# Two-layer feature interaction: VectorE instead of GpSimd subtracts the rounded squares, first in each step

### Which function is being tuned?

```python
def _cin_layer(x0, hidden, W, b, n_fields, h_prev):
    Wr = W.reshape(W.shape[0], n_fields, h_prev)
    z = jnp.einsum('ofh,bef,beh->boe', Wr, x0, hidden) + b[:, None]
    return jax.nn.relu(z)
x0 = jnp.transpose(x, (0, 2, 1))
z1 = _cin_layer(x0, x0, W1, b1, F, F)          # 128 outputs
direct1, nxt = (z1[:, :H1, :], z1[:, H1:, :])  # 64 + 64
hidden1 = jnp.transpose(nxt, (0, 2, 1))
z2 = _cin_layer(x0, hidden1, W2, b2, F, H1)    # 64 outputs
out = jnp.concatenate([direct1, z2], axis=1)
return jnp.sum(out, axis=-1)
```

### Which lines change?

The function `square_rests` and its call move from GpSimd's program to VectorE's: the same subtraction on the same tiles with the same semaphores. On VectorE it is called first in each step, ahead of the two layer-1 products. For GpSimd the call stood first in its step, ahead of the step's `low` tiles. The calls cover steps 4 to 63.

```diff
--- before.py
+++ after.py
@@ -431,16 +431,6 @@
             split_weights(3)
             help1(5)
 
-            def square_rests(k):
-
-                n = k - 2 * FIRST_SQ
-                if n < 0 or 2 * k >= NQ:
-                    return
-                pool.wait_ge(squares_made, 2 * FIRST_SQ + n + 1)
-                nc.gpsimd.tensor_tensor(squares[0:SQ, :], whole_squares[0:SQ, :],
-                                        squares[0:SQ, :].bitcast(fp32),
-                                        ALU.subtract).then_inc(squares_lo_made, 1)
-
             def rest(q, a):
                 t = (q - WHOLE) * NA + a
                 pool.wait_ge(hi_made, t + 1)
@@ -463,7 +453,6 @@
 
             help2(1)
             for k in range(FIRST_K - 1, LAST_K + 2):
-                square_rests(k)
                 for a in range(NA + 1):
                     if a == 2 and k >= FIRST_K:
                         for g in part2(k - 1, 3):
@@ -533,6 +522,16 @@
                     dve.wait_ge(turned, c // GRP)
                 nc.vector.reduce_sum(sums2[:, c % GRP, :], relus[:, :].rearrange("p (b e) -> p b e", e=E),
                                      AX_X).then_inc(reduced2, 1)
+
+            def square_rests(k):
+
+                n = k - 2 * FIRST_SQ
+                if n < 0 or 2 * k >= NQ:
+                    return
+                dve.wait_ge(squares_made, 2 * FIRST_SQ + n + 1)
+                nc.vector.tensor_tensor(squares[0:SQ, :], whole_squares[0:SQ, :],
+                                        squares[0:SQ, :].bitcast(fp32),
+                                        ALU.subtract).then_inc(squares_lo_made, 1)
 
 
             dve.wait_ge(first_rows, 16)
@@ -570,6 +569,7 @@
                 for g in part2(FIRST_K - 1, j):
                     group2(g)
             for k in range(FIRST_K, LAST_K + 2):
+                square_rests(k)
                 if 2 * k < NQ:
                     group1(2 * k)
                     group1(2 * k + 1)
```

### Where does the old version spend its time?

The page is one execution under the profiler, slowest core; times in us unless marked ns, Lnnn a source line. Parts: engine busy times, 40 slices in busy tenths (PEclk is TensorE's granted clock), DMA queues, the critical chain, the costliest instruction groups (busy, mean ns, idle before and its releaser), DMA issues.

```text
span 1652.0 us, 19906 instructions
## 1 busy us (share of the span) xinstructions
PE 1639.0 (99%) x7204; PEld 868.8 (53%) x7204; DVE 1565.0 (95%) x464; ACT 1173.0 (71%) x1318; POOL 1555.8 (94%) x706
## 2 busy tenths in 40 slices
PE   8999999999999999999999999999999999999998
PEld 3445545555455455455555554554555545545542
DVE  5799999999999999999999999999999999999977
ACT  2577776777777777767777777777677777777752
POOL 3699999999999999999999999999999999999984
PEclk9999999999999999999999999999999999999999
DMA  8786567676567665676665676656767667766433
GB/s 208 188 191 155 137 154 178 148 164 149 141 166 172 162 152 140 154 178 148 163 150 141 169 172 160 154 138 153 177 149 163 150 144 166 172 160 154 114 77 79
DMA packets 78083, 255.67 MB, mean 155 GB/s; under 512 B 14496, under 2 KB 15648, under 8 KB 77856
## 3 DMA queue, kind: packets, MB, share of 16 engines
q1 hardware_dynamic: 77840, 254.34, 64.8%
q10 hardware_dynamic: 144, 0.07, 0.0%
HBM read 136.38 MB, written 0.52 MB: 83 GB/s over the span
## 4 chain that ended last, share of the span: by engine, by line
PE 97%; DVE 1%; ACT 1%; POOL 1%; issue 0%; DMA 0%; ACTq 0%
PE z L683 54%; PE z L653 26%; PE z L662 13%; PE z L638 2%; PE z L615 2%; DVE pairs L501 1%; POOL low L447 1%; PE coarse_ps L595 0%; ACT high L810 0%; DMA x_fine<-xT 0%; PE z L603 0%; ACT h_base L821 0%; DVE pairs L520 0%; ACT pairs L768 0%; ACT coarse_ps L787 0%
## 5 line engine op out<-in xcount | busy, mean ns | idle before, releaser
L447 POOL TENSOR_TENSOR low<-pairs,high 128x1024 fp32r<-128x1024 f32 x488 | 1156.3, 2391 | 32.8 <-ACT high L810 32.8
L520 DVE TENSOR_TENSOR pairs<-x_fine,coarse_ps 128x3072 f32<-128x3072 f32 (+1 forms) x256 | 977.7, 3860 | 9.0 <-PE z L683 8.6
L683 PE MATMUL z<-pairs,w 128*64 128x512 f32 x4096 | 895.4, 595 | 0.7 <-DVE pairs L520 0.7
L810 ACT ACTIVATE high<-pairs 128x1024 fp32r<-128x1024 f32 x488 | 501.5, 1053 | 284.1 <-DVE pairs L501 180.0
L683 PEld LDWEIGHTS z<-pairs,w 128*64 128x64 f32 x4096 | 289.1, 137 | 574.4 <-issue 572.1
L501 DVE TENSOR_TENSOR pairs<-x_fine,coarse_ps 128x4096 f32<-128x4096 f32 (+1 forms) x124 | 545.7, 4402 | 44.2 <-PE z L662 40.7
L653 PE MATMUL z<-high,w_lo 128*128 128x512 f32 x976 | 380.5, 390 | 0.0
L653 PE MATMUL z<-high,w_hi 128*128 128x512 f32 x976 | 380.5, 390 | 0.0
L461 POOL TENSOR_TENSOR pairs<-x_fine,h_coarse 128x1024 f32<-128x1024 f32 x125 | 298.4, 2387 | 15.1 <-DMA h_coarse<-h_base 9.2
L800 ACT ACTIVATE coarse_ps<-h_coarse 128x1024 f32<-128x1024 f32 x217 | 220.9, 1018 | 75.3 <-DMA h_coarse<-h_base 62.4
L662 PE MATMUL z<-low,w_hi 128*128 128x512 f32 x976 | 242.0, 390 | 2.7 <-POOL low L447 2.7
(11 more groups left out here) (38 smaller groups left out, 262.8 us busy)
## 6 DMA issues: line engine op xcount, KB each, us to landing
h_coarse<-h_base SPq DMA_DIRECT2D x434, 256.0 KB, 4.4
x_coarse<-xT SPq DMA_DIRECT2D x252, 256.0 KB, 6.9
x_fine<-xT SPq DMA_DIRECT2D x128, 256.0 KB, 7.1
x_fine<-xT SPq DMA_DIRECT2D x64, 512.0 KB, 6.7
pairs<-h_base SPq DMA_DIRECT2D x14, 256.0 KB, 5.1
pairs<-w1t SPq DMA_DIRECT2D x8, 256.0 KB, 10.2
w<-w2t SPq DMA_DIRECT2D x1, 1024.0 KB, 7.0
y<-y_sb SPq DMA_DIRECT2D x8, 64.0 KB
```

Source lines behind the costliest of these rows:

```text
L447: nc.gpsimd.tensor_tensor(low1[:, q % PAIRS1, a], pairs1[:, q % PAIRS1, a], high1[:, t % HIGHS].bitcast(fp32), ALU.subtract).then_inc(lo_m ...
L520: nc.vector.tensor_tensor(products2(g)[:, 0:n], x_fine[:, c % FINE, 0:n], spread(s, n), ALU.mult).then_inc(pairs_made, 1)
L683: mm = nc.tensor.matmul(z2[F * h:F * h + F, c % 2], w2[:, NA * b + a, :], products2(g)[:, a, h * HALF:(h + 1) * HALF], start=(b == 0 and a ...
L810: nc.scalar.activation(high1[:, t % HIGHS], pairs1[:, q % PAIRS1, a], ACT.Copy).then_inc(hi_made, 1)
```

### What were the times without the change?

| | us |
|---|---|
| time, median of 3 runs | 1653.87 (1653.51 to 1654.09) |
| time of the profiled execution | 1653.83 |
| its span | 1652.0 |
| TensorE (PE) busy | 1639.0 (99%) |
| VectorE (DVE) busy | 1565.0 (95%) |
| GpSimd (POOL) busy | 1555.8 (94%) |
| ScalarE (ACT) busy | 1173.0 (71%) |
| the rests of the squares on GpSimd, 32x512, 60 of them | 76.3, 1.272 each |
| VectorE products of layer 1, 128x4096, in most steps two | 4.42 each |

### What did the forecast say?

TensorE was taken to bound the kernel; the rests fit VectorE's room, adding nothing to TensorE's path and removing nothing, less 0.3 us counted at the start: 1653.6 us, 8 times in 10 between 1650.8 and 1657.5 us.

### What happened to the run time?

About level: a run takes 0.45% more time than it did.

Over 20 executions each, the time went from a median of 1653.31 us (1651.88 to 1654.09) to 1664.01 us (1655.04 to 1703.15). The kernel before stays within 2.2 us; the changed one takes 1655.0 to 1655.7 us in 9 of its 20 executions and 1662.8 to 1703.2 us in the other 11. The ratio of the times is 1.0045 (95% interval 1.0027 to 1.0063); it leaves out the five executions that took over 1.5% longer than the shortest, so the median of all is the better picture of what a user gets: 10.7 us slower, and up to 48 us between one execution and another.

What follows compares the result with a forecast made beforehand.

Steps and rivals of the forecast that it cites:

- TensorE bounds the kernel, and relieving GpSimd gives nothing back: TensorE busy 1639.0 of 1652.0 us, waiting 2.7 us for GpSimd's `low`; of that 0.3 us counted as gain.
- VectorE has 0.78 us of room in a step and the rest fits, with 0.18 us to spare: Step's head: VectorE's second layer-1 product waits for TensorE's buffer, could start 0.78 us earlier; a 0.6 us rest fits.
- ScalarE's squares are in time: Ahead of the rest: ScalarE's rounded squares end at 835.29, half a microsecond before VectorE's first product starts at 835.81.
- The rest costs 0.6 us, priced by a reduce of 512 elements: Rest on VectorE: put at 0.6 us from the reduce, which lasts 0.68 us and delays the next product 0.59.
- The term of 36 us: All the rests on VectorE at 0.6 us each: 36 us in all, inside VectorE's room, nothing on TensorE's path.
- The strongest way to the other side: Rest and semaphore hold VectorE about 1.0 us, 0.2 over the room: some 12 us, 1666 us; slower by over 0.2%: 0.18.

Runs made afterwards that it cites:

- the short execution: The changed kernel's profiled execution among its shorter ones, same change against the kernel before: 1655.65 us.
- the long execution: The changed kernel run again unaltered to profile one of its longer executions: 1682.27 us, 29.3 us over the kernel before on the same chip.

### Why was the prediction wrong?

The forecast was no change: 1653.6 us, 8 times in 10 between 1650.8 and 1657.5, with a chance of 0.75 for a change within 0.2%. Measured: 1664.0 us in the median of 20, from 1655.0 to 1703.2, 10.7 us above the kernel before. The 9 short executions lie inside the forecast's range, the 11 others above it.

**The main cause** is that the subtraction (the rest of the squares), on VectorE, reads both its inputs from SBUF and is held up whenever a GpSimd instruction is under way as it starts: it takes 0.67 us when GpSimd stands still at that moment, and 2.2 to 5.3 us when it doesn't. That holds for all 240 rests of four traces but five, which started in the last 0.02 us of a GpSimd instruction and took 0.67 us too. With a sum of the same length and one SBUF input in its place (everything else as changed, the rests left out), all 60 took 0.67 us, also the two that started well inside a GpSimd instruction, and the kernel 1653.4 us, without the spread. With the subtraction moved to a place in the step where GpSimd is always busy, all 60 took 2.17 to 2.20 us and the kernel 1732.3 us.

The Trainium skill says so on its page "SBUF — State Buffer", section "Who interferes with whom": "A DVE instruction with two SBUF inputs contends with a GpSimd instruction that reads SBUF". The traces agree: one such rest took 2.85 us under a GpSimd instruction of 2.40 us. On the same page, section "SBUF: two separate sides", the Trainium skill adds that whichever of the two starts first keeps the other out for the whole instruction. Here too: GpSimd's instruction behind a rest took 2.85 us instead of 2.39.

Point by point:

- *TensorE bounds the kernel, and relieving GpSimd gives nothing back.* Right. GpSimd's busy time fell by 70.6 us (1555.8 to 1485.2) and TensorE's wait for it only from 2.7 to 2.6 us.
- *VectorE has 0.78 us of room in a step and the rest fits, with 0.18 us to spare.* Right, as far as it goes. VectorE's step without waiting came out at 25.05 us (a rest at 106.50 and one at 156.60 in the short execution, two steps apart) against TensorE's 25.23. So it is not the load as such that made it slower; but 0.18 us is too little to take up a rest that is 2.2 us late.
- *ScalarE's squares are in time.* Right: hardly any idle time ahead of the rests, 0.6 us once in the long execution.
- *The rest costs 0.6 us, priced by a reduce of 512 elements.* This step failed. The reduce has one SBUF input, the subtraction two, so the reduce is a price without GpSimd in the way. All of VectorE's work in the steady steps of the kernel before was of the kind that is not held up (products with one input in PSUM, reduces), so no row there showed the price of the other kind, and the place of the operands should have been the question. The term of 36 us measured 36 us where the rest finds GpSimd idle (0.60 us between starts); in an execution of 1682.3 us it was 31 us more, and with the rest in the place where GpSimd is always busy 91 us more.
- *The strongest way to the other side: a rest holds VectorE for about 1.0 us, 0.2 us more than the room, and 60 steps end at 1666 us.* Close to the median by its number, but by luck, for the mechanism is another: not every rest a little longer, but many at 0.67 us and some at 2.2 us and more.

**Why the time spreads.** The rest reaches the head of a step at about the time when GpSimd is between its last two `low` tiles of the step (its subtractions for layer 1). If the rest starts first, it takes 0.67 us and GpSimd waits; if GpSimd starts first, the rest is 2.2 us late, or 4.6 where it waits for a second instruction too. In a short and a long execution this was decided by less than 0.1 us. A late rest delays VectorE's products and through them ScalarE and GpSimd (behind one late rest GpSimd's next wait for ScalarE was 3.26 us, a step earlier 0.88), and with only 0.18 us of room in a step VectorE alone would need an estimated 12 steps to make up 2.2 us. In the long execution seen, the long rests came back in nearly every second step from 132 to 608 us, and for the remaining 1000 us none did. In the kernel before, the rest ran on GpSimd itself, in turn with GpSimd's other work, and took 1.27 us in the mean; VectorE had no instruction with two SBUF inputs in its steady steps, and 0.78 us of room.

**The 2.2 us that even the short executions lose** come from the first rest, 2.85 us long, at a time when VectorE has no lead over TensorE: TensorE's longest wait for a layer-2 product grew from 0.7 to 3.6 us, and the steady steps, as long as before, began 1.8 us later. With the sum of one SBUF input in the rest's place the wait stayed at 0.7 us.

What stays open: what at the start sends an execution into one course or the other. In the long one the first squares came some 2.5 us later (ScalarE waited 1.3 us for `x_fine`), which fits, but it is one execution; that a short delay put in by hand brings the long course about was not tried. The other long executions were not profiled; that they are long by the same cause is argued from the kernel with the sum of one SBUF input, of whose 10 executions none was long.

### What carries over to other kernels?

Before work is moved between GpSimd and VectorE, look at where its inputs lie: a VectorE instruction with both inputs in SBUF is priced with GpSimd's instructions beside it, not by a VectorE row with one input in SBUF or PSUM. Such a hold-up stands as busy time, not as idle time or a wait, so compare the shortest, the median and the longest duration of the group, and look at what GpSimd runs at the long ones. An engine with room of 0.2 us in a step of 25 us fits on average and still can't take a delay of 2 us; run such a kernel many times before its time is believed.

### What did the runs show that was not expected?

- A rest that is held up need not be next. Four times in the long execution GpSimd's next instruction went ahead of it as well: one rest started at 608.27 us and ended at 613.50, only 0.54 us after the second of two GpSimd instructions (the sixth `low`, to 610.6, and a `pairs` tile, 610.55 to 612.96).
- One kernel on one core had executions from 1655 to 1703 us at a granted clock of 0.996 to 0.998 throughout. The cause, seen in the one long execution profiled, was in the kernel, in a race between two engines for who starts first, not in the chip's clock.
- The gap of GpSimd's in which the rest fits, 0.4 to 1.1 us in nearly every step of the short execution, is itself a wait for ScalarE. GpSimd's waits for ScalarE ahead of its `low` tiles, this one and others, came to 105.3 us after the change and 32.8 us before.
